# Layer-0 attention: key exponentials transposed in blocks by VectorE and DMA in place of TensorE, query softmax in pairs of tiles

**Profile.** The page is one execution under the profiler, slowest core; times in us unless marked ns, Lnnn a source line. Parts: engine busy times, 40 slices in busy tenths (PEclk is TensorE's granted clock), DMA queues, the critical chain, the costliest instruction groups (busy, mean ns, idle before and its releaser), DMA issues. The chain is left out here.

```text
span 1551.8 us, 22766 instructions; the slowest of 8 cores (1541.6 to 1551.8 us)
## 1 busy us (share of the span) xinstructions
PE 1411.1 (91%) x7466; PEld 1068.0 (69%) x7466; DVE 1250.5 (81%) x2349; ACT 1041.1 (67%) x1793; POOL 916.1 (59%) x835
## 2 busy tenths in 40 slices
PE   7599999999999999999999999999998378984798
PEld 6467777777777777777777777777776356662586
DVE  2478899999989998999999999989987468984621
ACT  3577777777777777777777777777775345563510
POOL 0377777777777777777777777777776122232210
PEclk9799999999999999999999999999999579987899
DMA  8311111111111111111111111111100400125111
GB/s 263 99 41 55 55 55 56 68 42 41 42 42 44 53 42 41 42 47 63 42 42 42 42 47 50 41 42 42 37 5 1 156 27 28 35 91 192 63 53 42
DMA packets 30809, 89.64 MB, mean 58 GB/s; under 512 B 3938, under 2 KB 10916, under 8 KB 29412
## 3 DMA queue, kind: packets, MB, share of 16 engines
q1 hardware_dynamic: 30692, 88.19, 17.3%
HBM read 78.74 MB, written 9.44 MB: 57 GB/s over the span
## 5 line engine op out<-in xcount | busy, mean ns | idle before, releaser
L448 POOL TENSOR_TENSOR a_q_sm<-a_q_sm,a_q_inv 128x512 f32<-128x512 f32 x256 | 277.1, 1083 | 266.8 <-DVE a_q_inv L711 266.7
L459 POOL TENSOR_TENSOR a_q_T_lo<-a_q_raw,a_q_T_hi 128x512 fp32r<-128x512 f32 x256 | 342.0, 1336 | 0.2 <-ACT a_q_raw L633 0.2
L525 PE MATMUL a_qT_and_c<-a_k_expT,a_ctxT 128*128 128x512 f32 x512 | 262.1, 594 | 0.0
L612 ACT ACTIVATE a_k_exp<-a_k_bank,a_k_neg 128x1024 f32<-128x1024 f32 x126 | 142.1, 1128 | 97.6 <-DVE a_k_neg L693 97.6
L632 ACT CAST a_q_T_hi<-a_qT_and_c 128x512 fp32r<-128x512 f32 x256 | 151.1, 590 | 74.6 <-PE a_qT_and_c L532 65.2
L698 DVE TENSOR_REDUCE a_q_max<-a_q_bank 128x8 f32<-128x512 f32 x256 | 171.4, 669 | 34.1 <-PE a_q_bank L91 34.0
L701 DVE TENSOR_TENSOR a_q_sm<-a_q_bank,a_q_max 128x512 f32<-128x512 f32 x256 | 177.0, 692 | 8.8
L622 ACT ACTIVATE a_q_sm<-a_q_sm 128x512 f32<-128x512 f32 x256 | 163.9, 640 | 17.4 <-DVE a_q_sm L701 14.0
L691 DVE TENSOR_REDUCE a_k_max<-a_k_bank 128x1 f32<-128x1024 f32 x126 | 151.4, 1202 | 28.0 <-PE a_k_bank L91 28.0
L707 DVE TENSOR_REDUCE a_q_sum<-a_q_sm 128x8 f32<-128x512 f32 x256 | 173.2, 677 | 0.5 <-ACT a_q_sm L622 0.5
L532 PE MATMUL a_qT_and_c<-a_ident,a_q_sm 128*128 128x128 f32 x1024 | 155.8, 275 | 5.1 <-ACT a_q_raw L633 5.1
(11 more groups left out here) (270 smaller groups left out, 3128.3 us busy)
## 6 DMA issues: line engine op xcount, KB each, us to landing
a_ctx<-in_ctx_dram SPq DMA_DIRECT2D x32, 512.0 KB, 4.4
a_x<-in_x_dram SPq DMA_DIRECT2D x32, 512.0 KB, 3.6
a_ctxT<-in_ctx_T_dram SPq DMA_DIRECT2D x32, 512.0 KB, 3.3
b_wq_raw<-in_L_xattn_Wq_dram SPq DMA_DIRECT2D x8, 512.0 KB, 10.7
wo_raw<-in_L_xattn_Wo_dram SPq DMA_DIRECT2D x4, 1024.0 KB, 11.4
sign_raw<-in_L_ffn_sign_dram SPq DMA_DIRECT2D x4, 1024.0 KB, 20.7
kv_ctxT<-in_ctx_T_dram SPq DMA_DIRECT2D x8, 256.0 KB, 5.6
x_scratch<-a_o SPq DMA_DIRECT2D x4, 512.0 KB, 3.8
```

What stands on the lines that cost most here:

```text
L448: nc.gpsimd.tensor_tensor(sm, sm, q_inv[s % 2][:, :].unsqueeze(2).to_broadcast([P, H0, D0]), ALU.mult).then_inc(q_normed, 1)
L459: nc.gpsimd.tensor_tensor(lo[:, :, cols], q_raw[m % 2][:, :, :], hi[:, :, cols].bitcast(F32), ALU.subtract).then_inc(q_low, 1)
L525: nc.tensor.matmul(c_bank[:, :], ctxT[i % 2][:, m], k_expT[s % NKX][:, :], start=(m == 0), stop=(m == KT - 1)).then_inc(c_step, 1)
```

**Starting point.**

| what | value |
|---|---|
| time, median of 3 executions | 1555.49 us (1552.69 to 1653.17) |
| profiled execution, span of the slowest core | 1551.8 us (cores 1541.6 to 1551.8) |
| PE busy | 1411.1 us (91%) |
| DVE busy | 1250.5 us (81%) |
| ACT busy | 1041.1 us (67%) |
| POOL busy | 916.1 us (59%) |
| DMA, mean | 58 GB/s |

**Task.**

```python
def _L0_xattn_ref(q, k, v, Wq, Wk, Wv, Wo, bo, g):     # q = layernorm(x), k = v = ctx_4096, each 32 x 128 x 1024
    DIM, HEADS, DIM_HEAD = 128, 8, 64
    qh = jnp.einsum('bcn,oc->bon', q, Wq).reshape(b, HEADS, DIM_HEAD, -1)
    kh = jnp.einsum('bcn,oc->bon', k, Wk).reshape(b, HEADS, DIM_HEAD, -1)
    vh = jnp.einsum('bcn,oc->bon', v, Wv).reshape(b, HEADS, DIM_HEAD, -1)
    qh = jax.nn.softmax(qh, axis=-2) * SCALE            # over the 64 features of a head
    kh = jax.nn.softmax(kh, axis=-1)                    # over the 1024 positions
    context = jnp.einsum('bhdn,bhen->bhde', kh, vh)
    out = jnp.einsum('bhde,bhdn->bhen', context, qh).reshape(b, HIDDEN, -1)
    out = jnp.einsum('bcn,oc->bon', out, Wo) + bo[None, :, None]
    norm = jnp.maximum(jnp.sqrt(jnp.sum(out * out, axis=1, keepdims=True)), 1e-12)
    return out / norm * g * np.sqrt(DIM)
...
x = x + _L0_xattn_ref(_layernorm(x, axis=-1), ctx_4096, ctx_4096, ...)
x = x + _L0_ffn_ref(...)          # memory lookup, gated by an uncertainty of all rows
x = x + _L1_xattn_ref(...)        # attention over 32 heads
x = x + _L1_ffn_ref(...)          # one 1024 x 1024 product
```

**Modification.** The transposes of the key exponentials leave TensorE. VectorE transposes each 128x1024 tile in blocks of 32x32, into one of two tiles of blocks; 16 DMAs a batch, each of 32 partitions x 8 runs of 512 bytes, move the blocks to their partitions, and are issued at step -7 of the batch. The key work is issued up to six steps earlier. The query softmax works on two tiles at once, in a PSUM tile of two banks. ScalarE scales the mixing matrix and rounds its high half, GpSimd makes its low half and adds x, one addition of 1024 a batch. The moments are aggregated straight into their place, maxima are written negated, and raw and low halves share a place in SBUF.

```diff
-    "ctx_high": -15, "ctx_low": -12, "x_stats": -7, "x_scale": -7, "xn": -6, "xn_low": -4, "key0": -8, "key1": -6,
-    "key2": -3, "key3": -2, "key_exp0": -7, "key_exp1": -4, "key_exp2": -3, "key_exp3": -1, "key_sums": 6,
-    "c_copy": 8, "mix": 9, "scale_mix": 10, "out0": 11, "take0": 11, "out1": 13, "take1": 12, "sums": 14,
-    "norm_floor": 14, "norm_power": 14, "spread": 15, "scale_out": 15, "add_x": 20, "see_x1": 20,
+    "ctx_load": -22, "x_load": -9, "ctxT_load": -7, "shuffle": -7, "x1_store": 19,
+    "ctx_high": -19, "ctx_low": -17, "x_stats": -7, "x_scale": -7, "xn": -6, "xn_low": -3, "key0": -14, "key1": -12,
+    "key2": -10, "key3": -8, "key_exp0": -13, "key_exp1": -11, "key_exp2": -9, "key_exp3": -7,
+    "key_turn0": -13, "key_turn1": -11, "key_turn2": -9, "key_turn3": -7, "key_sums": 5,
+    "c_copy": 8, "mix": 9, "scale_mix": 10, "mix_low": 11, "out0": 11, "take0": 11, "out1": 13, "take1": 12, "sums": 14,
+    "norm_floor": 14, "norm_power": 14, "spread": 15, "scale_out": 15, "add_x": 17, "see_x1": 18,
 }
+
+QUAD = 32
+QUADS = P // QUAD
+BLOCKS = DM // QUAD
...
-        q_bank, kx_bank = psum("q_bank"), psum("kx_bank")
+        q_wide = psum("q_wide", DM)
...
+        def landing(name, shape):
+
+            with nc.sbuf_tensor(f"a_{name}_raw", shape, F32) as raw:
+                pass
+            lo = sb(f"{name}_lo", shape, F32R)
+            return sb(f"{name}_hi", shape, F32R), lo, raw
...
-        NX, NKX, NSM = 4, 3, 4
+        NX, NKE, NKS, NPAIR = 4, 2, 3, 3
...
+        k_exp = [sb(f"k_exp{r}", [P, DM]) for r in range(NKE)]
+
+        k_blocks = [opening.k_blocks, sb("k_blocks1", [P, BLOCKS, T0, QUAD])]
+        k_expT = [sb("k_expT0", [P, KT, HD0]), opening.k_expT]
+        q_neg, q_sum, q_inv = ([sb(f"{name}{r}", [P, 2 * H0]) for r in range(2)] for name in ("q_neg", "q_sum", "q_inv"))
+        q_sm = [sb(f"q_sm{r}", [P, 2 * HD0]) for r in range(NPAIR)]
+
+        q_T = [landing(f"q_T{half}", [P, KT // 2, T0, P]) for half in range(2)]
...
+        def shuffled(eng, i):
+
+            if i >= 0:
+                eng.wait_ge(k_shuffled[i % 2], 16 * QUADS * QUADS * (i // 2 + 1))
...
+            def load_ctx(i):
+                if i >= 2:
+                    done(sp, k_ready, T0 * (i - 2) + T0 - 1)
+                    sp.dma_start(ctx_raw[i % 2][:, :], ctx_in[i]).then_inc(ctx_loaded[i % 2], 16)
...
+            def shuffle_k(i):
+
+                done(sp, k_turned, T0 * i + T0 - 1)
+                done(sp, c_step, KT * (i - 2) + KT - 1)
+                for g in range(QUADS):
+                    for a in range(QUADS):
+                        sp.dma_start(k_expT[i % 2][g * QUAD:(g + 1) * QUAD, :, a * P:(a + 1) * P],
+                                     k_blocks[i % 2][a * QUAD:(a + 1) * QUAD, g::QUADS].rearrange("p m t i -> p m (t i)")
+                                     ).then_inc(k_shuffled[i % 2], 16)
...
+            def step(s):
+                issue(s, ("ctx_load", load_ctx), ("x_load", load_x), ("ctxT_load", load_ctxT), ("shuffle", shuffle_k),
+                      ("x1_store", store_x1))
...
-            def norm_q(s):
-                done(pool, q_inverted, s)
-                sm = q_sm[s % NSM][:, :].rearrange("p (h d) -> p h d", d=D0)
-                nc.gpsimd.tensor_tensor(sm, sm, q_inv[s % 2][:, :].unsqueeze(2).to_broadcast([P, H0, D0]),
+                hi, lo, raw = xn_hl[i % 2]
+                nc.gpsimd.tensor_tensor(lo[:, :], raw[:, :], hi[:, :].bitcast(F32),
+                                        ALU.subtract).then_inc(xn_low, 1)
+
+            def norm_q(n):
+                done(pool, q_inverted, n)
+                sm = q_sm[n % NPAIR][:, :].rearrange("p (h d) -> p h d", d=D0)
+                nc.gpsimd.tensor_tensor(sm, sm, q_inv[n % 2][:, :].unsqueeze(2).to_broadcast([P, 2 * H0, D0]),
                                         ALU.mult).then_inc(q_normed, 1)
 
             def low_q(s):
                 i, m = divmod(s, KT)
                 half, tile = divmod(m, KT // 2)
                 done(pool, q_stored, s)
-
-                done(pool, out_made, 2 * (i - 1) + half)
-                cols = slice(tile * P, (tile + 1) * P)
-                hi, lo = q_T[half]
-                nc.gpsimd.tensor_tensor(lo[:, :, cols], q_raw[m % 2][:, :, :], hi[:, :, cols].bitcast(F32),
-                                        ALU.subtract).then_inc(q_low, 1)
+                hi, lo, raw = (part[:, tile].rearrange("p t n -> p (t n)") for part in q_T[half])
+                nc.gpsimd.tensor_tensor(lo, raw, hi.bitcast(F32), ALU.subtract).then_inc(q_low, 1)
+
+            def low_mix(i):
+                done(pool, mix_high, i)
+                hi, lo, raw = (part[:, :, :] for part in mix_hl)
+                nc.gpsimd.tensor_tensor(lo, raw, hi.bitcast(F32), ALU.subtract).then_inc(mix_split, 1)
...
+            def add_x(i):
+                o = o_sb[i % 2][:, :]
+                done(pool, o_scaled, 2 * i + 1)
+                nc.gpsimd.tensor_tensor(o, x_sb[i % NX][:, :], o, ALU.add).then_inc(x1_made, 1)
...
+                issue(s, ("x_scale", row_scale), ("ctx_low", low_ctx), ("xn_low", low_xn), ("add_x", add_x))
...
-                done(pe, q_less, s - 1)
-                product(nc, q_bank[:, :], [a[:, m * P:(m + 1) * P] for a in xn_hl[i % 2]],
+                if m % 2 == 0:
+                    done(pe, q_less, s // 2 - 1)
+                product(nc, q_wide[:, (s % 2) * HD0:(s % 2 + 1) * HD0], [a[:, m * P:(m + 1) * P] for a in xn_hl[i % 2][0:2]],
                         [a[:, :] for a in wqT], True, True).then_inc(q_ready, 1)
-
-            def turn_k(s):
-                i, m = divmod(s, KT)
-                if m == 0:
-                    done(pe, k_exped, T0 * i + T0 - 1)
-                done(pe, kx_stored, s - 1)
-                for t in range(T0):
-                    mm = nc.tensor.transpose(kx_bank[:, t * P:(t + 1) * P], k_exp[i % 2][:, t, m * P:(m + 1) * P],
-                                             ident[:, :])
-                mm.then_inc(kx_turned, 1)
 
             def add_to_c(s):
                 i, m = divmod(s, KT)
                 if m == 0:
                     landed(pe, ctxT_loaded, i)
+                    shuffled(pe, i)
                     done(pe, c_copied, i - 1)
-                done(pe, kx_stored, s)
-                nc.tensor.matmul(c_bank[:, :], ctxT[i % 2][:, m], k_expT[s % NKX][:, :], start=(m == 0),
+                nc.tensor.matmul(c_bank[:, :], ctxT[i % 2][:, m], k_expT[i % 2][:, m], start=(m == 0),
                                  stop=(m == KT - 1)).then_inc(c_step, 1)
 
             def turn_q(s):
-                done(pe, q_normed, s)
+                done(pe, q_normed, s // 2)
                 done(pe, q_stored, s - 1)
                 for t in range(T0):
-                    mm = nc.tensor.transpose(qT_bank[:, t * P:(t + 1) * P], q_sm[s % NSM][:, t * P:(t + 1) * P], ident[:, :])
+                    at = (s % 2) * HD0 + t * P
+                    mm = nc.tensor.transpose(qT_bank[:, t * P:(t + 1) * P], q_sm[s // 2 % NPAIR][:, at:at + P], ident[:, :])
...
+                out = o_bank[1 - half][:, :].rearrange("p (a n) -> p a n", n=P)
                 for t in range(T0):
-                    mm = product(nc, o_bank[1 - half][:, :], [m[:, t] for m in mix_hl], [m[:, t] for m in q_T[half]],
+                    mm = product(nc, out, [m[:, t] for m in mix_hl[0:2]], [m[:, :, t] for m in q_T[half][0:2]],
...
+                    if s % 2 == 0:
+                        make_q(s)
+                        make_q(s + 1)
+                    add_to_c(s)
...
             def exp_k(i, t):
-                done(act, k_negated, T0 * i + t)
+                done(act, k_maxed, T0 * i + t)
+                done(act, k_turned, T0 * i + t - NKE)
                 if t == 0:
-                    done(act, kx_turned, KT * (i - 2) + KT - 1)
-                    done(act, k_inverted, i - 2)
-                nc.scalar.activation(k_exp[i % 2][:, t], key_bank(i, t)[:, :], ACT.Exp, bias=k_neg[:, t:t + 1],
-                                     accum_out=k_sum[i % 2][:, t:t + 1]).then_inc(k_exped, 1)
-
-            def copy_kx(s):
-                done(act, kx_turned, s)
-                done(act, c_step, s - NKX)
-                nc.scalar.copy(k_expT[s % NKX][:, :], kx_bank[:, :]).then_inc(kx_stored, 1)
-
-            def exp_q(s):
-                done(act, q_less, s)
-                nc.scalar.activation(q_sm[s % NSM][:, :], q_sm[s % NSM][:, :], ACT.Exp).then_inc(q_exped, 1)
+                    done(act, k_inverted, i - NKS)
+                nc.scalar.activation(k_exp[t % NKE][:, :], key_bank(i, t)[:, :], ACT.Exp, bias=k_neg[:, t:t + 1],
+                                     accum_out=k_sum[i % NKS][:, t:t + 1]).then_inc(k_exped, 1)
+
+            def exp_q(n):
+                done(act, q_less, n)
+                nc.scalar.activation(q_sm[n % NPAIR][:, :], q_sm[n % NPAIR][:, :], ACT.Exp).then_inc(q_exped, 1)
 
             def copy_q(s):
```

(212 more changed lines are left out.)

22 lines of the change are left out of this document (7 added, 15 removed).

**Estimate beforehand.** TensorE, VectorE and GpSimd, each near 30 us a batch with in-order waits, were to set a 32.2 us pace: 1555 - 102 + 7 = 1460 us, with 1420 to 1520 holding it 8 times in 10.

**Outcome.** The edit cost 14.3% of the run time.

The changed kernel takes 1777.9 us (1776.6 to 1778.4), 1.143 times the time before (95% interval 1.1416 to 1.145): 222 us slower. The profiled execution spans 1775.6 us. In some executions of any of these kernels the cores of one die have a lower granted clock and take longer (the kernel before once took 1647 us at 0.88 beside 0.96), and the ratios leave those out.

What follows compares the result with a forecast made beforehand.

Steps and rivals of the forecast that it cites:

- VectorE 29 to 31 us, GpSimd 29.8 us a batch: Layer-0 attention loop: VectorE, with the block transposes, needs 29 to 31 us; GpSimd, with addition and low half, 29.8.
- With three engines near 30 us and in-order waits among them, I expect a pace of about 32.2 us.: Layer-0 attention loop: the pace falls from 35.4 to about 32.2 us a batch, saving 102 us over 32 batches.
- The key transposes as 4.8 us a batch: TensorE in layer-0 attention: removing the key-exponential transposes takes away 54.5 us between 600 and 1000 us, 4.8 a batch.
- The first batch waits 7 us for its DMA: Start of the layer-0 attention loop: the first batch must wait for its DMA, adding about 7 us.
- The DMA as the strongest way to a slower end: Key-block DMAs: at 140 ns a packet, 40 us a batch with input loads, about 1700 us in all; held unlikely.
- 29.8 was put: TensorE in layer-0 attention: without the key transposes it would need 336 us between 600 and 1000 us, 29.8 a batch.

**Why the prediction was wrong.**

The prediction was 1460 us: TensorE, relieved of the key transposes, and VectorE and GpSimd, loaded with the moved work, would each need about 30 us a batch, and the batch would then take 32.2 us. It took 41.3.

The main cause: the low half of the mixing matrix was put on GpSimd, at the step in which TensorE needs it, behind other work in GpSimd's program: 6.7 us pass from the high half to its start. TensorE waits 5.8 us a batch for it. With this one piece back on VectorE the kernel took 1640.7 us, so 137 of the 222 us are the piece's place. In the kernel before, the same piece alone on GpSimd cost 110 us (1668.4 us), and with the addition of x there too 175 us (1730.1 us).

The rest: q in pairs puts 2.4 us of wide passes over q, where one tile's took 1.36, in VectorE's program ahead of two short pieces that TensorE waits for, the floor of the norms and, once it is back on VectorE, the low half. With the short pieces first, and no less work, 1640.7 us became 1557.8. These 83 us are not all a second fault of the changed kernel: of the waits that they remove, 1.0 us a batch at the norms is in it too, while 2.4 us a batch is the same low half, late on its other engine, where it also took 1.90 us beside GpSimd's addition instead of 0.69.

Point by point:

- *VectorE 29 to 31 us, GpSimd 29.8 us a batch.* Near enough: 275.3 and 266.9 us in 400, which hold 9.6 batches, are 29 and 28 us. The block transposes took 1.23 us each, the addition 2.35, the low half 1.27.
- *"With three engines near 30 us and in-order waits among them, I expect a pace of about 32.2 us."* This step failed. TensorE's waits were put at about 2 us a batch, from loads alone. They add up to 8.0 us a batch (76.8 in the 400), 5.8 of them decided by what stands ahead of one small piece in a queue. Busy shares can't show it; the step table of the diff, read for each engine, could: steps 9 to 11 of GpSimd.
- *The clock was left out.* TensorE's own work, 323 us in 400, is 33.7 us a batch although the transposes are gone; with the short pieces first, at clock 1.00 instead of 0.92, it is 363.6/11.6 = 31.3. The difference, some 2 us a batch, is put down to the lower clock behind the waits.
- *The key transposes as 4.8 us a batch.* Mis-sized: their rows overlap with their neighbours'. From start to start, without waits, 362 of them take 39.2 us of the 400, 0.108 us each, 3.5 us a batch.
- *The first batch waits 7 us for its DMA.* Mis-sized: the first context addition starts 15.1 us later, and 7.0 us more pass after the last.
- *The DMA as the strongest way to a slower end.* It was rightly held unlikely, but it was the wrong danger. By an estimate from the two pages' queue shares, the 139,264 added packets took 42 ns each on an engine ((35.8% x 1775.6 - 17.3% x 1551.8) x 16 / 139,264), not the mean of 140 ns of the kernel before, and no product of TensorE waits for them.

Does taking the key transposes off TensorE pay here? With the low half on VectorE and the short pieces first, the kernel is level with the one before: the pace is 0.6 us a batch shorter, and the start and the end give that back. It is still 98 us above the 1460 predicted: TensorE's own work is 31.3 us a batch where 29.8 was put, and it then waits 3.2 us a batch, mostly for normalized q from GpSimd and for its copies on ScalarE, about what the transposes had taken. Whether another order of q's chain would free it was not tried, nor an earlier place for the low half in GpSimd's own program.

**What to carry to other kernels.**

When a piece moves to another engine, write down what its new engine does in the same and the preceding step, and how long; on an in-order engine that list, not its busy share, is the piece's latency. Short pieces that the bottleneck waits for go ahead of wide passes in a program, and fusing passes makes the short ones behind them later. Look also at what GpSimd runs while VectorE makes the moved piece. A long wait on TensorE can cost clock as well: behind one of the 6.1 us waits here the granted clock was 0.50 (1.2 GHz) for 2.8 us, while the kernel whose longest waits are 1.4 us kept 1.00.

**What the runs showed of the hardware.**

In these traces a cast or copy of VectorE within SBUF that starts while GpSimd runs a 1024-wide addition or subtraction ends only after it. With the addition on GpSimd (736.55 to 738.92 us) the 427 ns cast, started at 736.79, ended at 739.21. The copy of the two moments in the kernel before, 128x2 and 2072 ns long, is the same (VectorE, then GpSimd, 717.18 to 719.59):

```profile
717.54 2.08 DVE L757 COPY x_moments<-a_x_mv 128x2 f32<-128x2 f32 x1
```
```profile
717.18 2.41 POOL L425 TENSOR_TENSOR a_ctx_hl_lo<-a_ctx,a_ctx_hl_hi 128x1024 fp32r<-128x1024 f32 x1
```

With the addition on GpSimd, which moves the copy to a moment at which GpSimd is idle, it takes 169 ns. The Trainium skill, page "SBUF — State Buffer", section "Who interferes with whom", says that a VectorE copy or cast in a two-port mode and a GpSimd instruction exclude each other for the whole instruction. The traces agree where GpSimd came first, with 2.42 us against 0.43; for a cast or copy the other order is not shown. A subtraction with both inputs in SBUF is stretched too: the low half on VectorE took 1.90 us where it started inside GpSimd's addition and 0.69 where it was done before it. There the order was the other way round: a piece of GpSimd of 128x1 that started 0.07 us after the low half took 0.67 us, where it took 0.19 in the changed kernel. So moving a piece to GpSimd can lengthen VectorE's own chain.
